# Recurrent stage of a two-layer kernel: results moved between PSUM banks, the sum of squares on GpSimd, the skip term D x on VectorE

### Which function is being tuned?

```python
for i in range(4):                       # layers; x is (8, 256, 128)
    x = x + _mamba2(_layernorm(x), ...)

def _mamba2(x, ...):
    zxbcdt = jnp.einsum('bld,de->ble', x, in_w)
    ...
    dt = jax.nn.softplus(zxbcdt[..., -NHEADS:] + dt_bias)     # 4 heads of 64
    xBC = jax.nn.silu(conv)                                    # convolution of 4 taps over the tokens
    ...
    def step(h, t_in):
        h = h * dA_t[:, :, None, None] + dBx_t[..., None] * B_t[:, None, None, :]
        y = jnp.einsum('bhpn,bn->bhp', h, C_t)
    ...
    y = y + Dp[None, None, :, None] * xs                       # the skip term
    y = y * jax.nn.silu(z)
    y = y * jax.lax.rsqrt(jnp.mean(y * y, axis=-1, keepdims=True) + EPS) * norm_w
    return jnp.einsum('ble,ed->bld', y, out_w)
```

### Which lines change?

Three results leave the rotating banks for free corners of other banks: the decay ends and the step sizes lie in bank 5 beside the transposed x (used before or after it), the transposed decays in bank 7 where the output lies. Six uses are left to rotate. The skip term is no longer a matmul with a diagonal matrix: VectorE computes x * D + Y from PSUM into a new buffer `yD`, and the gate reads that. GpSimd adds the squares of the two channel halves before TensorE sums them over the partitions. The order of the loops changes on every engine, as shown.

```diff
+    endsp, stepsp, acrossp = ps[:, 5, 0:16], ps[:, 5, 16:32], ps[0:48, 7, 0:P]
...
-    BC, X0, X1, Z0, Z1, CU, XT, AT, DT = range(9)
+    BC, X0, Z0, X1, Z1, XT = range(6)
...
@@ begin (TensorE), before the transposes of x into bank 5
                 wait(pe, s["dtx_ready"], g)
-                pe.wait_ge(s["silu_sb"], 5 * M + 3)
+                if p == 0:
+                    pe.wait_ge(s["x4_ready"], min(M + 2, UNITS))
+                else:
+                    pe.wait_ge(s["cu_sb"], min(M + 2, UNITS))
+                pe.wait_ge(s["silu_sb"], 5 * M + X1 + 1)
@@ output
-                pe.wait_ge(s["sq_ready"], h + 1)
+                pe.wait_ge(s["sum_ready"], h + 1)
...
-                    for c in range(2):
-                        pe.matmul(ssqp[:, i, :], m.sq[:, par, c * 256 + i * P:c * 256 + i * P + P], mem.ones[:],
-                                  start=(c == 0), stop=(c == 1))
+                    pe.matmul(ssqp[:, i, :], m.sum[:, par, i * P:i * P + P], mem.ones[:], start=True, stop=True)
@@ product
-                wait(pe, s["y2_ready"], g)
+                wait(pe, s["skip_ready"], 2 * g)
...
-                    out = Yp[:, c * 256:c * 256 + 256]
-                    pe.matmul(out, mem.diagD[:, l, c, :], m.xs[:, M % 2, c, p * 256:p * 256 + 256], start=True, stop=False)
@@ loop of TensorE
+                    if p == 1 and exists(U):
+                        decays_across(U, g)
                     if M >= 0:
                         begin(g, M, p)
+                    if p == 0 and exists(U):
+                        conv(U, BC)
+                    if p == 1 and exists(U):
+                        conv(U, Z0)
                     if g >= 1:
+                        if p == 1 and exists(U):
+                            pe.wait_ge(s["low_sb"], U + 1)
                         output(g - 1)
                     if M >= 0:
                         carried(g, p)
                     if p == 0 and exists(U):
-                        conv(U, BC)
                         conv(U, X0)
-                    if p == 1 and exists(U):
-                        decay_ends(U)
-                    if p == 1 and exists(U + 1):
+                        decay_ends(U, g)
+                    if p == 0 and exists(U + 1):
                         tokens_across(U + 1)
                     if p == 1 and exists(U):
-                        decays_across(U)
-                        for part in (X1, Z0, Z1):
-                            conv(U, part)
+                        conv(U, X1)
+                        conv(U, Z1)
                     if p == 1 and exists(U + 1):
-                        steps_of(U + 1)
+                        steps_of(U + 1, g)
                     if M >= 0:
                         product(g, M, p)
@@ loop of ScalarE
-                    if p == 1 and exists(U):
                         a.wait_ge(s["cu_mm"], U + 1)
-                        a.activation(m.au[:, U % 2, 32:48], shared(CU, U)[:, 0:16], ACT.Exp).then_inc(s["cu_sb"], 1)
-                    if p == 1 and exists(U + 1):
+                        a.activation(m.au[:, U % 2, 32:48], endsp, ACT.Exp).then_inc(s["cu_sb"], 1)
+                    if p == 0 and exists(U + 1):
                         tokens_out(U + 1)
                     if p == 1 and exists(U):
-                        for part in (X1, Z0, Z1):
+                        for part in (Z0, X1, Z1):
                             silu(U, part)
@@ gated (VectorE)
-                v.tensor_tensor(blocks(m.y2[:, par, :], 2), blocks(Yp, 2), m.gT[:, M % 2, :, p * 256:p * 256 + 256],
+                for c in range(2):
+                    v.scalar_tensor_tensor(out=m.yD[:, c, :], in0=m.xs[:, M % 2, c, p * 256:p * 256 + 256],
+                                           scalar=mem.Dcol[:, M // 4, c:c + 1], in1=Yp[:, c * 256:c * 256 + 256],
+                                           op0=ALU.mult, op1=ALU.add).then_inc(s["skip_ready"], 1)
+                v.wait_ge(s["skip_ready"], 2 * g + 2)
+                v.tensor_tensor(blocks(m.y2[:, par, :], 2), m.yD[:], m.gT[:, M % 2, :, p * 256:p * 256 + 256],
                                 ALU.mult).then_inc(s["y2_ready"], 1)
@@ loop of VectorE
+                    if p == 1 and exists(U):
+                        decays_split(U)
                     if M >= 0:
                         begin(g, M, p)
+                    if p == 0 and exists(U):
+                        softplus(U)
                     if g >= 1:
                         mean_square(g - 1)
                     if M >= 0:
                         weights(g)
-                    if p == 1 and exists(U):
-                        decays_split(U)
+                    if p == 0 and exists(U + 1):
+                        normalise(U + 1)
                     if g >= 1:
                         residual(g - 1)
-                    if p == 0 and exists(U):
-                        softplus(U)
+                    if p == 1 and exists(U + 2):
+                        statistics(U + 2)
                     if p == 1 and exists(U + 1):
+                        steps_in(U + 1)
                         tokens_low(U + 1)
                     ...
-                    if p == 1 and exists(U + 2):
-                        statistics(U + 2)
-                    if p == 1 and exists(U + 1):
-                        steps_in(U + 1)
                     if M >= 0:
                         gated(g, M, p)
-                    if p == 0 and exists(U + 1):
-                        normalise(U + 1)
@@ GpSimd; spread is split into spread (blkA) and spread_carry (blkU)
+            def squares(h):
+                par = h % 2
+                gp.wait_ge(s["sq_ready"], h + 1)
+                wait(gp, s["so_mm"], h - 1)
+                gp.tensor_tensor(m.sum[:, par, :], m.sq[:, par, 0:256], m.sq[:, par, 256:512], ALU.add).then_inc(s["sum_ready"], 1)
...
+                    if g >= 1:
+                        squares(g - 1)
+                    if p == 1 and exists(U):
+                        spread(U)
                     if M >= 0:
                         carried_values(g, M, p)
+                    if p == 1 and exists(U):
+                        spread_carry(U)
                     if g >= 1:
                         root(g - 1)
-                    if p == 1 and exists(U):
-                        spread(U)
```

More of the change, by code:

```diff
@@ L1013, in mamba_constants @@
             link(v.tensor_copy(mem.Dcol[rows, :, c], raw[rows, 2, :, 2 * c + hh]))
-    for l in range(L):
-        for c in range(2):
-            link(v.tensor_scalar(mem.diagD[:, l, c, :], mem.ident[:], mem.Dcol[:, l, c:c + 1], None, ALU.mult))
 RESET, NO_LIMIT = -30000.0, -1e30
@@ L1095, in mamba @@
         "x4_ready ax_ready u_ready a_ready cu_mm cu_sb aT_mm high_sb low_sb blk_ready blkU_ready ab_mm scan_ready carry_mm g_mm "
-        "g21_sb e_ready xs_mm dtx_ready dtxw_ready M_ready M21_ready y_mm y2_ready sq_ready so_mm ms_ready rs_ready "
+        "g21_sb e_ready xs_mm dtx_ready dtxw_ready M_ready M21_ready y_mm skip_ready y2_ready sq_ready sum_ready so_mm ms_ready rs_ready "
         "x_done ct_ready dt_step pads").split()}
@@ L1100, in unit_tiles @@
         return 4 * (M % 4)
-    BC, X0, X1, Z0, Z1, CU, XT, AT, DT = range(9)
+    BC, X0, Z0, X1, Z1, XT = range(6)
     order = []
     for M in range(-3, UNITS):
[L1105 to L1108, removed]
+        for part, U in ((BC, M + 1), (X0, M + 1), (XT, M + 2), (Z0, M + 1), (X1, M + 1), (Z1, M + 1)):
+            if 0 <= U < UNITS:
+                order.append((part, U))
     turn = {use: n for n, use in enumerate(order)}
@@ L1119, in shared_free @@
             part, U = order[n]
-            if part <= Z1:
+            if part == XT:
+                pe.wait_ge(s["xh_sb"], U + 1)
+            else:
                 pe.wait_ge(s["silu_sb"], 5 * U + part + 1)
-            else:
-                pe.wait_ge(s[{CU: "cu_sb", XT: "xh_sb", AT: "low_sb", DT: "x4_ready"}[part]], U + 1)
     def chunk(part):
@@ L1194, in conv @@
                     pe.wait_ge(s["wx_ready"], 5 * l + 5)
-                    cols = slice((part - Z0) * P, (part - Z0) * P + P)
+                    cols = slice((part == Z1) * P, (part == Z1) * P + P)
                     terms = [(m.Wzh[:, l % 2, cols], m.Wzl[:, l % 2, cols], slice(3, 259))]
@@ L1201, in conv, with decay_ends @@
                 last.then_inc(s["conv_mm"], 1)
-            def decay_ends(U):
+            def decay_ends(U, g):
                 a = m.au[:, U % 2, 0:16].rearrange("p (j i h) -> p j i h", j=2, i=2)
                 pe.wait_ge(s["a_ready"], U + 1)
[L1206 to L1209, removed]
+                wait(pe, s["dtx_ready"], g + 1)
+                pe.wait_ge(s["x4_ready"], U + 1)
+                pe.matmul(endsp[:, 0:8], mem.upto[:], a[:, :, 1, :], start=True, stop=True)
+                pe.matmul(endsp[:, 8:16], mem.after[:], a[:, :, 0, :], start=True, stop=True).then_inc(s["cu_mm"], 1)
             def tokens_across(U):
```

(34 more changed lines are left out.)

### What did one profiled run look like?

The page is one execution under the profiler, slowest core; times in us unless marked ns, Lnnn a source line. Parts: engine busy times, 40 slices in busy tenths (PEclk is TensorE's granted clock), DMA queues, the critical chain, the costliest instruction groups (busy, mean ns, idle before and its releaser), DMA issues. The chain is left out here.

```text
span 1321.1 us, 22944 instructions
## 1 busy us (share of the span) xinstructions
PE 1181.1 (89%) x8242; PEld 966.6 (73%) x8242; DVE 815.7 (62%) x2361; ACT 618.3 (47%) x1207; POOL 409.7 (31%) x443
## 2 busy tenths in 40 slices
PE   4899999984999999928999999999999729999996
PEld 3677677764999999926777777777777519999996
DVE  3667677753465455355777877777767454565644
ACT  2577777761343444414544545445445204545542
POOL 1354554543213311052442432343222234121101
PEclk9799999996999999968999999999999858999999
DMA  3200000003000000010000000000000022000000
GB/s 78 62 1 0 0 0 0 1 4 85 25 18 1 1 1 1 1 40 9 1 25 1 1 25 1 1 1 1 0 1 0 1 64 65 1 3 7 9 1 17
DMA packets 23627, 18.39 MB, mean 14 GB/s; under 512 B 3400, under 2 KB 22384, under 8 KB 23536
## 3 DMA queue, kind: packets, MB, share of 16 engines
q1 hardware_dynamic: 23536, 17.19, 4.5%
HBM read 16.13 MB, written 1.05 MB: 13 GB/s over the span
## 5 line engine op out<-in xcount | busy, mean ns | idle before, releaser
L625 DVE SCALAR_TENSOR_TENSOR tokens_a<-ps,gates,tokens_a 128x128 f32<-128x128 f32 x512 | 144.1, 344 | 212.0 <-PE ps L521 209.1
L313 POOL TENSOR_TENSOR probs<-probs,rden 128x1024 f32<-128x1024 f32 x64 | 121.3, 1895 | 145.3 <-DVE rden L291 145.3
L418 POOL TENSOR_TENSOR norm<-norm,neg_half 128x4 f32<-128x4 f32 x36 | 36.7, 1018 | 361.2 <-DVE norm L414 361.2
L551 ACT ACTIVATE tokens_b<-ps,cols 128x512 f32<-128x512 f32 x128 | 81.1, 684 | 125.0 <-PE ps L513 125.0
L551 ACT ACTIVATE f_hidden<-ps,cols 128x512 f32<-128x512 f32 x128 | 81.1, 684 | 101.5 <-PE ps L513 101.5
L521 PEld LDWEIGHTS ps<-f_W,f_hidden 128*128 128x128 f32 x1024 | 124.4, 192 | 5.2
L521 PEld LDWEIGHTS ps<-e_W,tokens_b 128*128 128x128 f32 x1024 | 124.0, 192 | 5.0
L521 PE MATMUL ps<-f_W,f_hidden 128*128 128x128 f32 x1024 | 124.6, 275 | 0.0
L242 ACT ACTIVATE probs<-ps,nm 128x256 f32<-128x256 f32 x256 | 118.3, 482 | 13.3 <-DVE nm L285 13.3
L521 PE MATMUL ps<-e_W,tokens_b 128*128 128x128 f32 x1024 | 124.4, 275 | 0.0
L1198 PE MATMUL ps<-m_xh,m_Wh 128*128 128x512 f32 x192 | 82.4, 429 | 28.5 <-ACT m_xh L1304 20.6
(11 more groups left out here) (228 smaller groups left out, 2776.3 us busy)
## 6 DMA issues: line engine op xcount, KB each, us to landing
e_W<-in_L_ffn_w_dram SPq DMA_DIRECT2D x32, 128.0 KB, 2.5
f_W<-in_L_ffn_w_dram SPq DMA_DIRECT2D x32, 128.0 KB, 2.3
m_cw<-in_L_attn_conv_w_dram SPq DMA_DIRECT2D x4, 768.0 KB, 4.1
in_all<-in_L_attn_in_w_dram SPq DMA_DIRECT2D x1, 1288.0 KB, 7.2
x_all<-in_L_attn_X_dram SPq DMA_DIRECT2D x4, 256.0 KB, 3.9
out_dram<-x_all SPq DMA_DIRECT2D x4, 256.0 KB, 2.3
Wq<-in_L_attn_Wq_dram SPq DMA_DIRECT2D x1, 512.0 KB, 5.3
Wpost<-in_L_attn_Wpost_dram SPq DMA_DIRECT2D x4, 128.0 KB, 5.4
```

The costliest lines, as they stand in the source:

```text
L313: g.tensor_tensor(slot, slot, rden[:, j1 % 4, :].rearrange("p (w o) -> p w o", o=1).broadcast_to([P, W, 256]), ALU.mult).then_inc(s["n_rea ...
L551: last = a.activation(self.mem.hidden[:, k % 2, h, :], self.H[:, k % 2, h, :], self.func, bias=self.bias_of(n, h))
L625: last = v.scalar_tensor_tensor(out=acc[:, t, :], in0=self.Y[:, j % 2, t * P:(t + 1) * P], scalar=self.gates(of)[:, t, gate:gate + 1], in1 ...
```

### How fast was the old version?

| | before |
|---|---|
| time, median of 3 | 1322.59 us |
| profiled execution: its own time | 1322.86 us |
| profiled execution: its span | 1321.1 us |
| TensorE busy (share of the span) | 1181.1 us (89%) |
| VectorE busy | 815.7 us (62%) |
| ScalarE busy | 618.3 us (47%) |
| GpSimd busy | 409.7 us (31%) |

### Did it help?

Change in run time: -4.3%.

The changed kernel takes 1266.13 us, median of four runs (1261.33 to 1269.89), against 1322.64 us before: the ratio is 0.9567, 95% interval 0.9532 to 0.9602, a gain of 56.5 us. The profiled execution took 1264.89 us, with a span of 1263.2 us.

What follows compares the result with a forecast made beforehand. TensorE was taken to bound the recurrent stage until VectorE took over, both needing nearly 23 us a unit; 25 us instead of 27.71 saves 2.7 us, 43 us over 16 units: 1322.6 less 43 gives 1280 us, range 1256 to 1306.

Steps and rivals of the forecast that it cites:

- What leaves TensorE shortens the unit: Recurrent stage: work removed from TensorE shortens a unit (two pairs, 27.71 us) until VectorE takes over; 3.4 us a unit removed.
- The terms of the removed work: TensorE, per pair: skip-term matmuls 1.3 us, half the squares' matmuls with ones about 0.4 us; together 1.7 us.
- The squares on GpSimd: Squares summed ahead need half the matmuls with ones, which hold up the output projection: about 0.4 us a pair gained.
- Part of the 1.65 us that TensorE idles may go: The new order puts convolutions in front of waits, so some TensorE idle time in a unit may vanish; no size given.
- 22.8 us a unit: VectorE work after two added skip operations a pair, 0.45 us each, 1.8 us a unit on top of 20.97.
- The way to the other side: VectorE becomes a serial chain: SBUF-only gate stretches 1.8 us a pair; 32 us lost, 1355 us; slower had chance 0.13.
- The 25 us a unit: Unit length taken because TensorE and VectorE both need nearly 23 us and wait for each other in turn.

### Why was the prediction right, and where it was wrong?

The prediction was 1280 us, in 1256 to 1306, faster with a chance of 0.84; 1266 us were measured. The number and the direction hold, the sum behind them only in part: the forecast took 2.7 us off a unit, reckoned from the work removed and with no number for the order, and the runs show 1.5 us for the work and 2.4 us for the order. That the total came so near is partly luck, since one term was too large and another was left at nothing. The main cause of the measured outcome is the new order of the loops with its banks: with that alone, and all matmuls as before, the kernel took 1286.2 us, 38 us less. TensorE's idle time between the first and the last scan fell from 26.4 to 7.4 us in it. The removed matmuls gave a further 20 us, and only because of the order: the same removals in the old order made the kernel slower, 1359.1 us. No run takes the banks and the order of each engine apart.

- "What leaves TensorE shortens the unit." This step failed. It was read from TensorE being busy for 26.06 of 27.71 us. In the old order, moving the skip term alone gave 1329.7 us and moving the squares' sum to GpSimd as well gave 1359.1 us, against 1324 us. With both moved, TensorE got waits of about 1.1 us a pair, and its granted clock in the stage fell from 0.98 to 0.84; the same matmuls which take 340.8 us in the changed kernel took 408.0 us, most of the difference (an estimate: 57 us) at the lower clock. A share of 94% busy told that TensorE was the limit, but not that its order would stay free of waits once VectorE's part of the loop got longer.
- The terms of the removed work, 1.3 us a pair for the skip term and 0.4 us for the squares, were well sized in durations: the product fell from 2.77 us to 1.46 us a pair, the delay of the output projection by the squares' sum from 0.81 to 0.37 us. In TensorE's busy time the two make 1.4 us a pair, not 1.7. They were wrong as a gain: of 44.8 us that left TensorE's busy time in the new order, 22.5 us came off the stage. The rest became idle time of TensorE (29.7 us instead of 7.4), most of it waiting for VectorE's normalised tokens (20.7 us instead of 5.4).
- The squares on GpSimd were forecast to gain 0.4 us a pair. With them put back on TensorE the kernel took 1261.4 us, which is not told apart from the change: beside the moved skip term they gain nothing that was measured. With the skip term left on TensorE, in the new order, they gained 13 us (1286.2 to 1273.4 us).
- "Part of the 1.65 us that TensorE idles may go" was the mis-sized term: the sum gave it no microsecond. The order alone took 37.3 us from the stage, 2.4 us a unit (15.5 units lie between first and last scan): 19.0 us of idle time, most of it one wait of 1.4 us a unit for a bank that ScalarE was reading, and 18.3 us of busy time for the same matmuls. Of the latter, some 14 us (an estimate from one unit of each) show at an equal clock (25.17 us busy in a unit instead of 26.06, at the edges of gaps that closed and where one kind of matmul follows another), and the rest goes with the granted clock, from 0.98 to 0.99.
- VectorE was forecast to rise to 22.8 us a unit and to share the limit. It needs 313.3 us in the stage, 20.2 us a unit, where it needed 319.4 us before: the skip term costs 477 ns an operation (450 was the estimate), but the subtraction fell from about 2460 to 680 ns and the copy of C from about 1440 to 426 ns, because they no longer run beside GpSimd's long multiplications. What this was worth in time stays open: with the multiplications put back to their old place the kernel took 1271.5 us, but then another operation of VectorE met them. That VectorE's chain then ends last was right: TensorE idles 29.7 us in the changed kernel, for VectorE most of all.
- The way to the other side, a gate that stretches by 1.8 us because it reads SBUF alone, did not happen: it takes 757 ns, 692 before. The way to a slower time that the runs did show was another, the waits and the clock of the old order with the work removed, and the prediction did not have it.
- The 25 us a unit that the forecast took, because two engines with nearly 23 us each would wait for each other, came out as 370.5 / 15.5 = 23.9 us.

### What carries over to other kernels?

Moving work off a busy engine paid here only with an order of the loop that had something to run while the moved work, now on a longer path, came back; change the order first and measure it alone, since here it was worth more than the move. Look at the waits that the move will create in each turn of the loop, and count the TensorE clock with them: here the kernel with short waits in every pair lost more through slower matmuls (67 us, most of them at the lower clock) than through the length of the waits (27 us). Once a second engine's chain ends last, stop removing work from the first.

### What did the runs show of the hardware?

- With waits of 1.05 to 1.4 us about three times in a unit, TensorE's granted clock was 0.84 over the stage; in one unit it fell to 1.2 GHz after a wait of 1.20 us and came back some 10 us later, during back-to-back convolutions. With one such wait a unit it was 0.98. The same matmuls took 408.0 us busy at 0.84 and 340.8 us at 0.99. The Trainium skill ("TensorE: Matmul & The Clock Gate", section "A second HAM failure mode: psum-queue depth-cycling") tells of another kernel in which frequent short idles between groups of matmuls made the clock swing between its two levels and cost throughput; these traces show such a swing (0.95, 0.50 and 0.99 in neighbouring stretches of one unit), though no run varies the idles alone.
- VectorE's subtraction of two SBUF operands took 2.47 us beside a GpSimd multiplication and 0.68 us away from it. With those multiplications moved, an operation of VectorE on 128x4 values met them instead and took 0.88 us on average, against 0.17 us. Its scan, which reads PSUM and a table in SBUF, showed no such loss: 2.29 us at 797.00 in the changed kernel, where a GpSimd multiplication of 2.37 us began at 797.88, and 2.28 to 2.29 us on average in every run.
